# Expert rows that carry their token, a combine stage with 8 KB loads and shared powers, and the last attention item in two pairs of banks

## The edit

Five things are done.

- Expert stage: `xb = x_rows + b2` is made on VectorE one block ahead, and each scattered row is the expert's product plus `xb`, so that it holds x + b2 + product. x is no longer read back into `x2_sb`. GpSimd issues the gather ahead of the scatter.
- Routing: the rows of `by_token` stand in the order of the tokens. The weights are turned on TensorE, written to DRAM and read back in that order; all 64 diagonal matrices are made at the end of the expert stage.
- Combine stage: a partition holds 32 tokens in a row; loads are of one unit or two (8 KB per partition), all issued at the start, each to a tile of its own; stores have 2 or 4 KB per partition.
- Combine stage: power and shift are made for two units at a time, shift, eps and the sum with it on VectorE; the bias runs six units behind the statistics.
- Attention: the last item's odd pairs use `s_bank` in place of `t_bank`.

```diff
+def in_scores_bank(it, p):
+    return it == ITEMS - 1 and p % 2 == 1
@@ weights(it, p)
-                wait(eng, act_exp, NPAIR * it + p)
+                if it == ITEMS - 1 and p > 0:
+                    if p == 1:
+                        eng.wait_ge(dve_max, NPAIR * ITEMS)
+                    eng.wait_ge(act_exp, NPAIR * it + p - 1)
+                else:
+                    wait(eng, act_exp, NPAIR * it + p)
+                dst = s_bank if in_scores_bank(it, p) else t_bank
@@ experts, sync
-                    eng.dma_start(b2_sb[now.parity][:, :], b2[e].partition_broadcast(P)).then_inc(ld_b2[now.parity], 16)
-                if now.is_number(0):
-                    for q in range(4):
-                        eng.dma_start(x2_sb[...], x2[...]).then_inc(x2_back, 16)
+                    wait(eng, dve_xb, c.count(1, 0, 0))
+                    eng.dma_start(b2_sb[near.parity][:, :], b2[e].partition_broadcast(P)).then_inc(ld_b2[near.parity], 16)
+                if now.is_number(1):
+                    load_end(eng)          # weights in token order, g3, b3
@@ experts, scalar and vector, behind the last block
+            for n in range(NT):
+                a.activation(diagonal[:, 0, n, :], ident[:, :], ACT.Identity, scale=weight[:, 0, n:n + 1])
+            for n in range(NT):
+                v.tensor_scalar(diagonal[:, 1, n, :], ident[:, :], weight[:, 1, n:n + 1], None, ALU.mult)
@@ experts, vector
-                                                   b2_sb[was.parity][:, :].unsqueeze(1).to_broadcast([P, 2, D]), ALU.add)
+                                                   xb[was.parity][:, 2 * n:2 * n + 2, :], ALU.add)
+                        if j == 5:
+                            eng.wait_ge(ld_x[near.parity], near.of_parity(16 * BT, 16 * BT))
+                            eng.wait_ge(ld_b2[near.parity], near.of_parity(16, 16))
+                            wait(eng, dve_y, c.count(1, 0, 0))
+                            v.tensor_tensor(xb[near.parity][:, :, :], x_rows[near.parity][:, :, :],
+                                            b2_sb[near.parity][:, :].unsqueeze(1).to_broadcast([P, BT, D]), ALU.add).then_inc(dve_xb, 1)
@@ combine
+        U, NB, NG = NT // 2, 8, 4
+        chunks = [(0, 1)] + [(u, 2) for u in range(1, U - 1, 2)] + [(U - 1, 1)]
+        groups = [(u, 2) for u in range(0, U - 2, 2)] + [(U - 2, 1), (U - 1, 1)]
+        BEHIND = 6
+            for b, (u0, n) in enumerate(chunks):
+                eng.dma_start(got[b][:, :, :], rows[:, 2 * K * u0:2 * K * (u0 + n)]).then_inc(landed[b], 16)
+            for b, (u0, n) in enumerate(chunks):
+                eng.wait_ge(scaled, u0 + n)
+                eng.dma_start(ends[:, 2 * u0:2 * (u0 + n)], got[b][:, 0:2 * n, :]).then_inc(stored, 16)
...
+            # GpSimd: one power for each group, then the gains of the group before
+                    g.tensor_tensor(rstd[j % NG][:, 0:m], ve[j % NG][:, 0:m], half[:, 0:m], ALU.pow).then_inc(rs, 1)
...
+            # TensorE: four products for each unit, none with x
+                for t in range(2):
+                    for k in range(K):
+                        last = pe.matmul(y[u % NB][:, t, :], diagonal[:, k, 2 * u + t, :], t_got[:, at + t * K + k, :],
+                                         start=(t == 0 and k == 0), stop=(t == 1 and k == K - 1))
...
+            # VectorE: statistics of u, bias of u - 6, then aggregation, var + eps, and shift of the group before
+                if u >= BEHIND:
+                    add_bias(u - BEHIND)
```

More of the change, by code:

```diff
@@ L735, in weights @@
                     eng.wait_ge(m_placed[p // 4][it % 2], 16 * (it // 2 + 1))
-                wait(eng, act_exp, NPAIR * it + p)
+                if it == ITEMS - 1 and p > 0:
[5 more added lines that the diff above has]
+                dst = s_bank if in_scores_bank(it, p) else t_bank
                 rows = [slice(TILE * c, TILE * c + ROWS + 1) for c in range(2)]
-                banks = [t_bank[:, 512 * c:512 * (c + 1)] for c in range(2)]
+                banks = [dst[:, 512 * c:512 * (c + 1)] for c in range(2)]
                 if is_cross(it):
@@ L981, in keep @@
             return outer.enter_context(nc.sbuf_tensor(name, shape, dt))
-        x2_sb = keep("x2_sb", [P, NT, D])
-        weight = [keep(f"weight{k}", [P, NT]) for k in range(K)]
+        g_row, b_row = keep("g3_row", [P, D]), keep("b3_row", [P, D])
+        weight = keep("weight", [P, K, NT])
+        w_turned = keep("w_turned", [K * NT, P])
+        diagonal = keep("diagonal", [P, K, NT, P])
         expert_of = keep("expert_of", [1, NBLK], I32)
@@ L1018, in route @@
         b1_turned = sb("b1_turned", [P, E * FJ])
+        weights = sb("weights", [P, K, NT])
+        weight = [weights[:, k, :] for k in range(K)]
         prob = sb("prob", [P, NT, E])
@@ L1053, in route @@
         half_i = sb("half_i", [P, NH], I32)
+        tile_n = sb("tile_n", [P, NH], I32)
+        odd_i = sb("odd_i", [P, NH], I32)
         twice = sb("twice", [P, NH])
@@ L1083, in _ @@
                 load_w2(eng, e, n)
+            eng.wait_ge(w_act, 1)
+            eng.dma_start(w_dram[:, :], w_turned[:, :]).then_inc(w_out, 16)
             eng.wait_ge(b1_stored, 16)
@@ L1119, in _ @@
                 pe.matmul(total_bank[:, 0:P], tables.ident[:, :], tables.ident[:, :], start=True, stop=True)
+            eng.wait_ge(weighed, 1)
+            pe.transpose(w_bank[0:K * NT, 0:P], weights[:, :, :].rearrange("p k n -> p (k n)"), tables.ident[:, :]).then_inc(w_pe, 1)
         @block.vector
@@ L1211, in _ @@
             eng.wait_ge(gap_e, 1)
-            then(v.tensor_scalar(sm[:, :], weight[1][:, :], 1.0, None, ALU.add))
-            then(v.reciprocal(weight[0][:, :], sm[:, :]))
-            v.tensor_tensor(weight[1][:, :], weight[1][:, :], weight[0][:, :], ALU.mult)
+            then(v.tensor_scalar(sm[:, :], weight[1], 1.0, None, ALU.add))
+            then(v.reciprocal(weight[0], sm[:, :]))
+            v.tensor_tensor(weight[1], weight[1], weight[0], ALU.mult).then_inc(weighed, 1)
             eng.wait_ge(inverted, 1)
@@ L1225, in _ @@
             v.tensor_scalar(empty[:, :], plus_1, 0.0, None, ALU.is_equal)
[L1226 to L1232, removed]
+            then(v.tensor_scalar(number[:, :], plus_1, -1.0, 0.0, ALU.add, ALU.max))
+            then(v.tensor_scalar(batch_i[:, :], number[:, :], 2, 8, ALU.logical_shift_right, ALU.logical_shift_left))
             then(v.tensor_scalar(half_i[:, :], number[:, :], 1, 1, ALU.logical_shift_right, ALU.bitwise_and))
@@ L1235, in _ @@
             v.tensor_tensor(from_row[:, :], from_f[:, :], twice[:, :], ALU.add)
+            v.tensor_scalar(tile_n[:, :], number[:, :], 1, 8, ALU.logical_shift_right, ALU.logical_shift_left)
+            v.tensor_tensor(empty[:, :], empty[:, :], tables.spare[:, :], ALU.mult)
+            then(v.tensor_scalar(odd_i[:, :], number[:, :], 1, None, ALU.bitwise_and))
+            then(v.tensor_tensor(to_f[:, :], tile_n[:, :], odd_i[:, :], ALU.add))
+            then(v.tensor_tensor(twice[:, :], twice[:, :], empty[:, :], ALU.add))
+            v.tensor_tensor(to_row[:, :], to_f[:, :], twice[:, :], ALU.add)
 class Turn:
@@ L1297, in experts @@
         x_rows = two(sb, "x_rows", [P, BT, D])
+        xb = two(sb, "xb", [P, BT, D])
         xh = two(sb, "xh", [P, DC, BLK], F32R)
@@ L1364, in cycle @@
                 far, was = c.block(2), c.block(-1)
+                if far.exists():
+                    wait(eng, ld_x[far.parity], far.of_parity(16 * BT))
+                    g.tensor_copy(from_now[far.parity][:, :], from_row[:, bass.ds(far.number * BT, BT)]).then_inc(from_copied, 1)
+                    wait(eng, pe_x, c.count(1, 0, 1))
+                    wait(eng, dve_xb, c.count(1, 0, 1))
+                    eng.wait_ge(from_copied, c.count(1, 2, 1))
+                    g.tensor_tensor(carrier[:, :], from_row[:, 0:1], from_row[:, 1:2], ALU.add)
+                    for t in range(BT):
+                        g.indirect_dma_start(x_rows[far.parity][:, t, :], None, x2.rearrange("b p t d -> (b p t) d"),
+                                             bass.IndirectOffsetOnAxis(ap=from_now[far.parity][:, t:t + 1], axis=0),
+                                             bounds_check=T - 1).then_inc(ld_x[far.parity], 16)
                 if was.exists():
@@ L1375, in cycle @@
                                              y_rows[:, t, :], None, bounds_check=T * K + NBLK * BLK - 1).then_inc(y_stored, 16)
[L1376 to L1387, removed]
             run_blocks(eng, cycle)
@@ L1436, in cycle @@
                         eng.wait_ge(pe_y, c.count(FJ, -1, FJ))
-                        eng.wait_ge(ld_b2[was.parity], was.of_parity(16, 16))
+                        eng.wait_ge(dve_xb, c.count(1, 0, 0))
                         wait(eng, y_stored, c.count(16 * BT, -1, 0))
@@ L1512, in cycle @@
                         last.then_inc(pe_x, 1)
-            for n in range(32):
+            for n in range(26):
```

(145 more changed lines are left out.)

92 lines of the change are left out of this document (38 added, 54 removed).

## What the kernel has to compute

```python
x = _layernorm(x + _attn(x, x, x, ..., True), ln1_g, ln1_b)
x = _layernorm(x + _attn(x, encoder_output, encoder_output, ..., False), ln2_g, ln2_b)
# _moe: each of T = 4096 tokens goes to K = 2 of E = 8 experts; topw (softmax of two) sums to 1
h = gelu(einsum('td,edf->etf', xf, w1) + b1[:, None, :])          # FF = 1024
eo = einsum('etf,efd->etd', h, w2) + b2[:, None, :]
out = einsum('etd,te->td', eo, combine)
x = _layernorm(x + out, ln3_g, ln3_b)
```

## Baseline

| | |
|---|---|
| time, median of 3 runs | 1274.23 us (1266.69 to 1277.79) |
| profiled execution: time, span | 1276.79 us, 1275.0 us |
| TensorE busy, share of the span | 1162.9 us, 91% |
| VectorE, ScalarE, GpSimd busy | 986.1, 847.6, 583.4 us |
| VectorE weight split (L1454), 128x512 | 312 times, 692 ns |
| granted TensorE clock, mean | 0.962 |
| attention ends, expert stage about, combine stage | near 690 us, 735 to 1214 us, 1214.6 to 1275 us |
| DMA in the combine stage, from 1215 us | 12.90 MB, mean 215 GB/s |

### Profiler output for the unedited kernel

One profiled execution on the slowest core, in us unless ns is written; L12 is line 12 of the kernel. 1 busy time (PEld: TensorE's weight loads), 2 busy tenths in 40 slices (PEclk: granted clock), 3 DMA queues, 4 the chain that ended last, 5 costly groups with the idle time before them and its releaser, 6 DMA issues. The chain is left out here.

```text
span 1275.0 us, 33167 instructions
## 1 busy us (share of the span) xinstructions
PE 1162.9 (91%) x11542; PEld 1002.3 (79%) x11542; DVE 986.1 (77%) x1824; ACT 847.6 (66%) x1677; POOL 583.4 (46%) x832
## 2 busy tenths in 40 slices
PE   4499999999999999999894599999999999999985
PEld 4378887778767777777663499999999999999953
DVE  2458888888898888888765878888888888888545
ACT  2246555555566666666451279999999998999644
POOL 3004654564465454463421034454455455455258
PEclk9679999999999999999996599999999999999998
DMA  5777877787787787777400397677677777668175
GB/s 125 169 165 172 183 167 175 170 186 173 190 191 169 183 189 171 194 181 149 101 19 19 132 308 236 219 244 238 220 234 249 220 225 249 210 231 250 44 230 174
DMA packets 144393, 234.55 MB, mean 184 GB/s; under 512 B 21281, under 2 KB 114977, under 8 KB 138145
## 3 DMA queue, kind: packets, MB, share of 16 engines
q1 hardware_dynamic: 132512, 203.77, 60.4%
q0 software_dynamic: 10048, 28.85, 6.8%
q10 hardware_dynamic: 1728, 0.53, 0.2%
HBM read 175.98 MB, written 56.39 MB: 182 GB/s over the span
## 5 line engine op out<-in xcount | busy, mean ns | idle before, releaser
L438 ACT ACTIVATE probs<-t_bank 128x768 f32<-128x768 f32 (+1 forms) x256 | 235.1, 918 | 226.4 <-PE t_bank L752 123.3
L1454 DVE TENSOR_TENSOR wl<-w_raw,wh 128x512 fp32r<-128x512 f32 x312 | 215.3, 692 | 27.3 <-ACT wh L1420 7.1
L1420 ACT ACTIVATE wh<-w_raw 128x512 fp32r<-128x512 f32 x312 | 199.1, 640 | 2.2 <-DMA w_raw<-in_L_xattn_e_w_dram 2.2
L550 DVE TENSOR_REDUCE maxima<-s_bank 128x4 f32<-128x1024 f32 x128 | 156.0, 1218 | 41.0 <-PE s_bank L715 40.5
L1496 PE MATMUL h_bank<-xh,wh 128*128 128x256 f32 x624 | 179.6, 288 | 1.5 <-DVE xl L1458 1.5
L1448 DVE TENSOR_TENSOR hl<-h,hh 128x256 fp32r<-128x256 f32 x312 | 133.0, 426 | 57.9 <-ACT h L1410 53.0
L1496 PE MATMUL h_bank<-xl,wh 128*128 128x256 f32 x624 | 176.6, 283 | 0.0
L1478 PE MATMUL y_bank<-wh,hh 128*128 128x256 f32 x624 | 175.7, 282 | 0.7 <-DVE hl L1448 0.6
L1496 PE MATMUL h_bank<-xh,wl 128*128 128x256 f32 x624 | 176.0, 282 | 0.0
L1478 PE MATMUL y_bank<-wh,hl 128*128 128x256 f32 x624 | 176.0, 282 | 0.0
L1478 PE MATMUL y_bank<-wl,hh 128*128 128x256 f32 x624 | 175.3, 281 | 0.0
(11 more groups left out here) (286 smaller groups left out, 2894.5 us busy)
## 6 DMA issues: line engine op xcount, KB each, us to landing
w_raw<-in_L_xattn_e_w_dram SPq DMA_DIRECT2D x78, 1024.0 KB, 7.6
q_stack<-qk_bounce SPq DMA_DIRECT2D x64, 256.0 KB, 4.1
k_stack<-qk_bounce SPq DMA_DIRECT2D x64, 256.0 KB, 7.2
qk_bounce<-q_hi SPq DMA_DIRECT2D x64, 128.0 KB
qk_bounce<-q_lo SPq DMA_DIRECT2D x64, 128.0 KB
qk_bounce<-k_hi SPq DMA_DIRECT2D x64, 128.0 KB
qk_bounce<-k_lo SPq DMA_DIRECT2D x64, 128.0 KB
q_stack<-qk_bounce SPq DMA_DIRECT2D x64, 128.0 KB, 4.6
```

Source lines behind the costliest of these rows:

```text
L438: a.activation(probs[g % 2][:, 2 * (p % 2):2 * (p % 2) + 2].rearrange("p h a s -> p h (a s)")[:, :, 0:cols], t_bank[:, :].rearrange("p (h ...
L550: v.tensor_reduce(maxima[s][:, :, half, :, i].rearrange("p q c -> p c q"), s_bank[:, :].rearrange("p (c q k) -> p c q k", c=2, q=ST), axis ...
L1420: a.activation(piece(wh[near.parity], j), piece(w_raw[near.parity], j), ACT.Copy).then_inc(act_w, 1)
L1454: v.tensor_tensor(piece(wl[near.parity], j), piece(w_raw[near.parity], j), piece(wh[near.parity], j).bitcast(F32), ALU.subtract).then_inc( ...
```

## Measured

Faster: a run takes 1.0% less time than it did.

The changed kernel takes 1261.51 us (median of 20 runs, 1258.49 to 1269.88) against 1276.88 us for the kernel before in the same series (20 runs). The ratio is 0.9898 with a 95% interval of 0.9882 to 0.9914, which is 11.0 to 15.1 us of the 1276.88 (the two medians alone differ by 15.4 us, as the changed kernel's runs spread to the slower side). The profiled execution took 1260.75 us with a span of 1258.8 us.

The account below looks back on a forecast made before the run. GpSimd was taken to set the combine stage's pace and TensorE the expert stage's. From 1274.2 us, minus 12 (combine), minus 2.5 (attention), plus 1 (expert stage) gave 1260.7, so 1260 us; range 1251 to 1269.

Parts of the forecast that it names:

- 12 us in the combine stage: Combine stage: moving three of GpSimd's five operations to VectorE or removing them saves 16 x 0.75 = 12 us.
- 2.5 us at the end of attention: Last attention item: weights products no longer wait for the exponential ahead, over seven pairs that can run ahead; 2.5 us saved.
- 1 us lost in the expert stage: Expert stage: TensorE is the limit, matmuls run two slices behind, so the new VectorE addition costs 1 us in all.
- the next limit: Combine stage: TensorE at 1.95 us and VectorE at about 2 us become the limit, some 2.2 us per unit with hand-overs.
- fill and tail near their length: Combine stage: the fill and the tail (statistics, power, two scalings, bias, store) stay near their length.
- One power for two units: Combine stage: one power serves two units, so GpSimd needs 1.27 + 0.69 / 2 = 1.6 us per unit.
- the rise forecast: Expert stage: the addition, about 0.7 us per block of 11.4 us, lifts VectorE from 83.6 to about 90%.
- The forecast's strongest way to the slower side: Expert stage: addition waits for gathered rows and bias, TensorE loses 27 us, total 1287 us; slower by over 1%: 0.06.
- One row with a wait of 0.76 us: Last attention item: each weights product waits for the exponential ahead of it, 0.76 us in the row shown.

## Looking back

### Why the prediction was right, and where its terms were not

The prediction was 1260 us, a saving of 14 us from three terms: 12 us in the combine stage, 2.5 us at the end of attention, and 1 us lost in the expert stage. The kernel took 1261.5 us and saved 11 to 15 us. The total came out, but each of the terms was off, and that they sum to nearly the forecast is in part luck: the expert stage gained 2 us where a loss of 1 us was forecast, which made up for 3 of the some 6 us that were missing elsewhere.

**The main cause.** The largest part of the gain is that GpSimd no longer sets the pace of the combine stage. Before, its five operations let one of the 16 items of 256 tokens pass every 2.92 us; now it has the power and the gain alone, and such a unit passes every 2.27 us. The stage fell from 60.4 to 52.1 us. With the three small operations put back on GpSimd, for each unit by itself, it took 57.4 us, so 5.3 of its 8.2 us are that relief. The other 3 us stayed with that edit; no run divides them among the token-carrying rows, the diagonals made beforehand and the early loads. Loads and stores of half the size made the stage 1.8 us shorter, so larger transfers are not the cause.

**The limit after, right in the main.** The prediction named TensorE and VectorE as the next limit at some 2.2 us per unit. It was VectorE at 2.27 us from where the bias sets in; TensorE's products took 1.74 us per unit, not 1.95, and set the pace of the first six units alone. Without the bias addition, 13.9 us of VectorE's work, the stage fell by 7.7 us to 44.4 us.

**The 12 us of the combine stage, mis-sized: 8.2 us.** The term was 16 units at 0.75 us each, with fill and tail near their length, and it failed in both. The period fell from 2.92 to 2.27 us, 0.65 us for a unit or 10.4 us for 16. Another 2.2 us were lost at the ends. The fill, first load to first statistics, fell by 1.6 us (7.7 to 6.1), but what follows the start of the last statistics grew by 4.4 us, from 10.0 to 14.4. (The time from the first to the last statistics, 42.7 us before and 31.6 now, is not the pace of the stage: with the five operations back on GpSimd it was 31.6 us too, as eight buffers for the sums in place of four let the statistics run ahead.) Power and shift now come for two units together and the bias runs six units behind the statistics, so at the end GpSimd and VectorE still have a backlog to work off. VectorE's timeline in the changed kernel, at its end (start, length, idle before), shows it:

```profile
1247.88 0.68 DVE L1691 TENSOR_TENSOR got<-got,b_row 128x512 f32<-128x512 f32 x1
1250.37 1.21 DVE L1721 SCALAR_TENSOR_TENSOR shift<-mv,rstd 128x2 f32<-128x2 f32 x1 [1.81 <-POOL rstd L1648]
1251.50 4.15 DVE L1691 TENSOR_TENSOR got<-got,b_row 128x512 f32<-128x512 f32 x5
```

Five bias additions, 4.15 us, stand behind the last shift in VectorE's order, and it is idle for 1.81 us ahead of that shift, though the gain of the first of the five had ended at 1245.6 us. Neither a shorter lag nor another order at the end was tried. A sum of (units) x (period saved) is right for the middle of a pipeline, and a deeper pipeline pays part of it back at its end.

**One power for two units, right in the count and worth little.** The prediction counted 1.27 + 0.69 / 2 us for GpSimd. The shared power over four columns took 1.01 us, not 0.69, and the gain 1.38 us. With a power and a shift for each unit a unit took 2.49 us in place of 2.27, but the tail was 2.2 us shorter, and the stage only 0.9 us longer.

**The expert stage, wrong in sign: -2.0 us in place of +1.** The addition on VectorE was expected to delay TensorE a little. VectorE rose from 83.6 to 86.7 of 100 us, about half of the rise forecast (a block takes 11.85 us in the changed kernel's trace, not the 11.4 of that sum), and TensorE lost nothing: it was busy through 420.00 of the 420 us from 760 to 1180 us. The prediction did not look at what the new order of gather and scatter does. With the scatter put first again TensorE waited 2.9 us for a gathered block and the stage took 485.3 us against 482.2; the kernel before had such a wait of 1.4 us. With one trace of each of these two this is an indication. The forecast's strongest way to the slower side, 0.7 us in each of 39 blocks, did not come about.

**The end of attention, mis-sized: 1.6 us in place of 2.5.** The stretch from the last item's first exponential to routing was 2.46 us shorter, which looks like the forecast. But the eight exponentials of that item start within 13.04 us instead of 14.68, and with one pair of banks alone put back they take 14.68 again. The other 0.8 us are in the chain behind, whose length varied from 16.8 to 18.0 us over traces with the same instructions, with the clock granted under the twelve products of the last output projection: they start 0.12 us apart at 1.00 and 0.21 us apart at 0.50. The step that failed is the size of the waits. One row with a wait of 0.76 us was carried over to seven pairs, less some for other work, but in the trace before only three of the products waited for an exponential, 1.45 us in all: that one and these two (start, length, instruction, idle before).

```profile
661.47 0.51 PE L742 MATMUL t_bank<-q_stack,k_stack 49*128 49x256 f32 x4 [0.41 <-ACT probs L438]
670.50 0.50 PE L742 MATMUL t_bank<-q_stack,k_stack 49*128 49x256 f32 x4 [0.28 <-ACT probs L438]
```

Between the other pairs TensorE had other products to do.

**Not in the sum: routing, +1.1 us.** In all seven traces of changed kernels routing is longer than before, by 1.0 to 2.3 us. GpSimd's first operation of the expert stage came 0.28 us behind the last row number (`from_row`) before; in the changed kernel's own trace it comes 1.0 us behind the last one (`to_row`): the turned weights' store is issued at 723.35 us and takes 0.49 us of the queue, just as VectorE ends. That the stage's end waits for this store is likely, but no run leaves it out. Two more small operations on VectorE, about 0.5 us, are the rest.

### What to carry to other kernels

When one engine sets the pace, list its operations per item, move the small ones to where there is room, and read the new pace from the next engine's whole list; then count what the deeper pipeline still has in hand when the last item is in. Compare stages between traces, not totals: here the same 650 us of attention differed by up to 15 us between executions, as much as the whole change. Read every row of a wait before one of them is multiplied. A new order of issue on a queue deserves a term of its own, even where it looks like tidying.

### What the runs showed of the hardware

Operations of VectorE with two inputs in SBUF and GpSimd's gain wait for each other. In the changed kernel's combine stage VectorE's shift takes 0.13 us alone, at 1217.88 us, and 1.07 us at 1238.83 us, where GpSimd's gain is at work; the bias takes 0.68 us, or 1.16 us where it starts in a gain; the gain takes 1.27 us in the kernel without bias and 1.38 us on average beside it. A shift that starts at 1234.30 us ends at about 1235.3 us, where the first of the two gains begun at 1234.01 us is due to end. In the kernel before the wait ran the other way too: GpSimd's `minus_mean` took 0.18 us at 1223.67 us, with VectorE idle, and 0.67 us at 1249.49 us, behind a bias of 0.69 us begun at 1249.42 us.

The Trainium skill, "SBUF — State Buffer", section "SBUF: two separate sides", calls the pair of ports that VectorE and GpSimd share "an exclusive lock, not a bandwidth split", held for a whole instruction. The trace agrees for the gain: a small operation is prolonged by the rest of the gain (0.94 us for a shift), not by a share of its own length. It does not agree for the power: a bias that started at 1233.55 us, in the middle of a power of 1.01 us begun at 1233.03 us, took its 0.68 us as if alone, and so it was in four groups.

So the cost of a small operation on VectorE depends on when it starts. Of the 4.53 us that two units take in the middle of the changed stage, 0.94 us in the shift and 0.48 us in a bias are such waits. With a shift for each unit there was one wait of 0.80 us in each unit, about as much in all, and that is why a unit took only 0.22 us longer.

The loads of the changed combine stage, all issued at the start and with stores beside them only from 1225.2 us on, moved 396 to 448 GB/s in 13 of the 15 slices in which the DMA engines were at nine tenths:

```profile
DMA  0699999999999999965500900630270027009391
GB/s 0 102 352 448 408 427 439 420 420 445 402 396 439 427 414 396 337 243 212 216 0 31 365 0 0 269 127 0 96 300 0 0 96 300 0 25 371 142 386 65
```

In the kernel before, the 4 KB loads moved 404 to 423 GB/s in three of the first slices, ahead of any store, and later loads and stores mixed 236 to 312 GB/s at eight or nine tenths. TensorE waited 1.1 us for loads in the whole changed stage, so the rate decided little here.
